# Graph attention kernel: constants, edge masks and row sums moved ahead of the main slots, other key rounds and another order in the last scored slot

**Profile.** One profiled execution on the slowest core, in us unless ns is written; L12 is line 12 of the kernel. 1 busy time (PEld: TensorE's weight loads), 2 busy tenths in 40 slices (PEclk: granted clock), 3 DMA queues, 4 the chain that ended last, 5 costly groups with the idle time before them and its releaser, 6 DMA issues.

```text
span 1800.7 us, 44640 instructions
## 1 busy us (share of the span) xinstructions
PE 1760.4 (98%) x14472; PEld 1595.1 (89%) x14472; DVE 1113.4 (62%) x1812; ACT 947.5 (53%) x1655; POOL 777.2 (43%) x691
## 2 busy tenths in 40 slices
PE   8999999979999999999999999999999999999997
PEld 5899999968988988888888889988888888998885
DVE  2667776866666666666666666666666666666532
ACT  2344444445555555555555555555555555555543
POOL 0444443214444444444444444444444444444444
PEclk9999999979999999999999999999999999999998
DMA  6133334466656554655555556556564655556421
GB/s 212 47 85 85 92 103 111 122 150 168 169 145 171 150 170 135 172 153 155 154 155 157 161 149 188 152 156 169 151 172 143 164 156 155 153 155 182 129 79 57
DMA packets 291516, 258.07 MB, mean 143 GB/s; under 512 B 105968, under 2 KB 221936, under 8 KB 291312
## 3 DMA queue, kind: packets, MB, share of 16 engines
q1 hardware_dynamic: 277920, 244.97, 48.8%
q10 hardware_dynamic: 13392, 10.51, 1.8%
HBM read 199.25 MB, written 56.10 MB: 142 GB/s over the span
## 4 chain that ended last, share of the span: by engine, by line
PE 91%; SPq 2%; issue 2%; DMA 2%; DVE 1%; ACT 1%; POOL 1%; POOLq 0%; ACTq 0%; DVEq 0%
PE bank L1664 29%; PE bank L1678 20%; PE low_banks L939 10%; PE low_banks L1638 9%; PE bank L1699 9%; PE bank L939 5%; PE bank L1691 4%; PE bank L1658 2%; PE bank L486 2%; SPq L1354 1%; PE bank L1706 1%; PE low_banks L462 0%; DMA stage<-in_L_cond_Wq 0%; SPq L658 0%; PE bank L502 0%
## 5 line engine op out<-in xcount | busy, mean ns | idle before, releaser
L1664 PE MATMUL bank<-kx,xt_main 128*128 128x160 f32 x4096 | 599.9, 300 | 0.0
L1664 PEld LDWEIGHTS bank<-kx,xt_main 128*128 128x128 f32 x4096 | 575.8, 191 | 3.0
L1504 POOL TENSOR_TENSOR res<-res,xk 128x512 f32<-128x512 f32 x128 | 163.7, 1279 | 451.5 <-ACT res L1543 451.5
L1561 ACT ACTIVATE wtt<-bank 128x384 f32<-128x384 f32 (+1 forms) x256 | 109.8, 429 | 432.5 <-PE bank L1691 432.5
L1397 DVE TENSOR_TENSOR sc<-bank,masks 128x320 f32<-128x320 f32 x256 | 125.7, 491 | 328.2 <-PE bank L1664 326.2
L1548 ACT ACTIVATE kx<-low_banks 128x1920 f32<-128x1920 f32 (+5 forms) x201 | 306.3, 1524 | 37.4 <-PE low_banks L1638 37.3
L1486 POOL TENSOR_TENSOR sc<-sc,mx 128x640 f32<-128x640 f32 x128 | 160.1, 1272 | 301.5 <-DVE mx L1409 301.5
L1678 PE MATMUL bank<-ws_h,xh_main 128*128 128x512 f32 x512 | 222.1, 434 | 3.5 <-DVE res L1423 3.4
L1638 PE MATMUL low_banks<-key_tile,a_rows 32*128 32x160 f32 (+3 forms) x4288 | 202.8, 315 | 6.4 <-ACT kx L1548 5.8
L1678 PE MATMUL bank<-ws_h,xl_main 128*128 128x512 f32 x512 | 204.7, 400 | 0.0
L1678 PE MATMUL bank<-ws_l,xh_main 128*128 128x512 f32 x512 | 203.2, 397 | 0.0
(11 more groups left out here) (146 smaller groups left out, 2937.6 us busy)
## 6 DMA issues: line engine op xcount, KB each, us to landing
rows_main<-in_x SPq DMA_DIRECT2D x256, 128.0 KB, 3.7
xs<-in_x SPq DMA_DIRECT2D x64, 512.0 KB, 4.7
xk<-in_x SPq DMA_DIRECT2D x64, 512.0 KB, 3.7
res<-c_dram SPq DMA_DIRECT2D x64, 512.0 KB, 5.4
out<-res SPq DMA_DIRECT2D x128, 256.0 KB, 3.4
adj<-in_mask_BxSxSx_ik SPq DMA_DIRECT2D x32, 440.0 KB, 5.3
adj<-in_mask_BxSxSx_ik SPq DMA_DIRECT2D x128, 110.0 KB
vbd<-v_dram SPq DMA_DIRECT2D x768, 10.0 KB
```

The lines of the kernel that those rows point to most:

```text
L1504: pool.tensor_tensor(res[:, p.par, b, :], res[:, p.par, b, :], xk[:, p.par, b, :], ALU.add).then_inc(res_ready, 1)
L1664: mm = nc.tensor.matmul(dst, xt[:, j, p.ring + b, :], kx[:, t.par, :, 2 * j:2 * j + 2, w * NG:w * NG + NG] .rearrange("p r c m -> p c r m" ...
```

**Timings so far.**

| what | value |
|---|---|
| median of three runs | 1803.17 us (1800.65 to 1807.22) |
| profiled execution, its span | 1803.32 us, 1800.7 us |
| busy share of the span: TensorE, VectorE, ScalarE, GpSimd | 98%, 62%, 53%, 43% |
| TensorE in the chain that ended last | 91% |
| TensorE busy from 360 to 400 us | 27.1 us of 40 |
| TensorE busy from 1770 to 1801 us | 18.6 us of 31 |
| granted TensorE clock, whole span | 0.99 |
| granted TensorE clock, 365 to 375 us; 1780 to 1785 us | 0.50; 0.50 |

**Computes.**

```python
# x (128,128,512), cond (128,512), adj (128,128,128,11); H=16, dh=32, 20 keys
row_zero = x.sum(-1) == 0
q_exp = where(row_zero[..., None], 0, cond[:, None, :])
self_feat = concat([x, q_exp]) @ W_self.T + b_self
output = self_feat
for d in range(2):
    A = (adj if d == 0 else swapaxes(adj, 1, 2))[:, :, :20, :]
    mask, label = A.sum(-1) > 0, A @ w_bias + b_bias
    kv = self_feat[:, :20]
    q, k = self_feat @ Wq[d].T + bq[d], kv @ Wk[d].T + bk[d]      # split by head
    w = softmax(where(mask, q @ k.T / sqrt(dh), -9e15) + label)   # per head
    output += (w @ kv) @ Wout[d] + bout[d]                        # per head
out = x + relu(output)
```

**Modification.** In the key stage the row sums for the zero test are no longer eight fp32r products per half: GpSimd adds the four chunks, and one fp32 product sums them over the partitions. In the last half the constants are turned after the fourth value and stored among the value stores; pair 0's constants are loaded before the last value's store. The first edges and the row sums of pair 0 are loaded one half sooner, and its row sums, zero flags and second mask are computed in the key stage. The edge mask is written over the edge counts, so each count waits for the mask before it. Windows of two batches generate their keys in one round of eight units and those of four or six batches in two rounds of four, where all had three rounds. In slot 0 the scores of pair 0 come ahead of the mask's transpose. In the last slot that scores, both self features run whole, the first in a bank of its own ahead of the older pair's values. The diff, cut to its core:

```diff
+        def store_constants(n):
+            sp.wait_ge(z_turned, n + 1)
+            for r in range(NQ):
+                for e in range(2):
+                    o = Q * r + ZQ * e
+                    sp.dma_start(v["z_dram"][e, :, :, r, bass.ds(n * HALF, HALF)]
+                                 .rearrange("h p (q i) -> q (h p) i", i=Q), zt[o:o + MQ]).then_inc(z_stored, 16)
...
                 for s in k_stored:
                     sp.wait_ge(s, 16 * C)
                 v["early_loads"](sp)
-            if last:
-
                 sp.wait_ge(pe_feat, C * HALVES)
                 sp.wait_ge(f_low, C * HALVES)
                 v["late_loads"](sp)
             for m in range(NK):
                 d, c = m // C, m % C
+                if last and m == NK - 1:
+                    v["first_constants"](sp)
...
+                if last and m == 3:
+                    store_constants(n)
             if last:
                 v["first_loads"](sp)
-            sp.wait_ge(z_turned, n + 1)
-            for r in range(NQ):
-                for e in range(2):
-                    o = Q * r + ZQ * e
-                    sp.dma_start(v["z_dram"][e, :, :, r, bass.ds(n * HALF, HALF)]
-                               .rearrange("h p (q i) -> q (h p) i", i=Q),
-                                 zt[o:o + MQ]).then_inc(z_stored, 16)
+            else:
+                store_constants(n)
...
-            if last:
-                v["early_mask"](dve)
...
-            turn_constants(n)
+                if last and m == 3:
+                    turn_constants(n)
+                if last and m == 4:
+                    v["early_weights"](dve)
+                if last and m == 5:
+                    v["early_mask"](dve)
+            if last:
+                v["early_flags"](dve)
+            else:
+                turn_constants(n)
...
+        def add_chunks(n, par):
+
+            pool.wait_ge(x_turned, C * n + C)
+            if due(n):
+                pool.wait_ge(pe_sum, n)
+            for j in range(1, C):
+                if j > 1:
+                    pool.wait_ge(chunks_added, (C - 1) * n + j - 1)
+                pool.tensor_tensor(chunk_sum[:], x_cols(xt, 0, par) if j == 1 else chunk_sum[:], x_cols(xt, j, par),
+                                   ALU.add).then_inc(chunks_added, 1)
...
             if not tail:
+                add_chunks(n + 2, par)
                 x_lows(n + 2, par)
+            elif not last:
+                pool.wait_ge(pe_feat, C * HALVES)
+                v["early_clear"](pool)
             constants_low(n)
 
+        add_chunks(0, 0)
...
+        add_chunks(1, 1)
...
-                if m == 5:
+                if m == (2 if last else 5):
                     constants_high(n)
+            if tail and not last:
+                v["early_sums"](act)
...
         def sums(n, par):
 
-            pe.wait_ge(x_low, C * n + C)
-            for j in range(C):
-                for k, part in enumerate((xh, xl)):
-                    mm = nc.tensor.matmul(slot_bank(1 - par, SUM_SLOT), ones[:], x_cols(part, j, par),
-                                          start=(j == 0 and k == 0), stop=(j == C - 1 and k == 1))
-            mm.then_inc(pe_sum, 1)
+            pe.wait_ge(chunks_added, (C - 1) * (n + 1))
+            nc.tensor.matmul(slot_bank(1 - par, SUM_SLOT), ones[:].bitcast(F32), chunk_sum[:],
+                             start=True, stop=True).then_inc(pe_sum, 1)
 
         def features(n, par, jo):
+
+            if jo == 0:
+                pe.wait_ge(x_low, C * n + C)
...
-    mk = sb("mk", [P, N], F32)
...
+    def closing(p):
+        return isinstance(p.k, int) and p.n == PAIRS - 1
+
+    def out_bank(p, b):
+
+        return bank[5 - AGES * PAIRS % 2] if closing(p) and b == 0 else OUT
...
+    def rounds(t):
+
+        if isinstance(t.k, int):
+            lo, hi = window(t)
+            if hi - lo == 2:
+                return (tuple(range(2 * C)),)
+            if hi - lo < WIN:
+                return (tuple(range(C)), tuple(range(C, 2 * C)))
+        return ROUNDS
+
+    def gone(t):
+
+        if isinstance(t.k, int):
+            return sum(len(rounds(Pair(u // 4, u % 4))) for u in range(min(t.n, PAIRS + AGES - 1)))
+        return NR * t.n - 4
+
+    def round_at(t, place):
+        n = len(rounds(t))
+        return {1: (0, None, None), 2: (0, None, 1), 3: (0, 1, 2)}[n][place]
...
+        if d == 1:
+            dve.wait_ge(m_done[0], g + 1)
+        elif due(g):
+            dve.wait_ge(m_done[1], g)
...
-        nc.vector.tensor_scalar(mk[0:R, 0:X], cn[0:R, 0:X], 0.0, MASKED, ALU.is_le, ALU.mult).then_inc(masked, 1)
+        nc.vector.tensor_scalar(cn[0:R, 0:X], cn[0:R, 0:X], 0.0, MASKED, ALU.is_le, ALU.mult).then_inc(masked, 1)
...
+    def early_flags(dve):
+        dve.wait_ge(set_once, 3)
+        nonzero_rows(dve, Pair(0, 0))
+        count_and_weigh(dve, 0, 1)
+        total_and_mask(dve, 0, 1)
+
+    def row_sums(act, p):
+        act.wait_ge(xs_loaded, 16 * p.n + 16)
+        if p.back(1).real():
+            act.wait_ge(nz_ready, 2 * p.n)
+        for b in range(2):
+            nc.scalar.activation(xs[:, b, :], xs[:, b, :], ACT.Copy, accum_out=sums[:, b:b + 1]).then_inc(summed, 1)
+
+    def early_sums(act):
+        row_sums(act, Pair(0, 0))
+
+    def early_clear(pool):
+        pool.memset(nzm[:], 0.0).then_inc(set_once, 1)
+        pool.wait_ge(set_once, 1)
+        for b in range(2):
+            pool.memset(nzm[:, :, ZK * b:ZK * b + 2], 1.0).then_inc(set_once, 1)
...
+    def first_constants(sp):
+
+        sp.wait_ge(v["z_stored"], 16 * 2 * NQ * 2 * v["KBLOCKS"])
+        sp.wait_ge(zc_cleared, 1)
+        load_constants(sp, Pair(0, 0))
...
-                elif t.n < 2:
-                    sp.wait_ge(zc_cleared, t.n + 1)
-                load_constants(sp, t)
+                elif t.n == 1:
+                    sp.wait_ge(zc_cleared, 2)
+                if not (isinstance(t.k, int) and t.n == 0):
+                    load_constants(sp, t)
...
                     sp.wait_ge(cleared, 1)
+                    for s in v["v_stored"]:
+                        sp.wait_ge(s, 32 * DIRS * C * v["KBLOCKS"])
...
             g = edge_group(t if t.c % 2 == 0 else t.back(1))
-            if has_edges(g) and (due(g) or t.c % 2):
+            if has_edges(g) and due(g):
...
-        def keys_out(t, j):
-            act.wait_ge(pe_gen, NR * t.n + 1 + j)
-            lo, hi = window(t)
-            nc.scalar.activation(taken(t, j, lo, hi), generated(j, lo, hi), ACT.Copy).then_inc(gen_taken, 1)
+        def keys_out(t, place):
+            g = round_at(t, place)
+            if g is None:
+                return
+            act.wait_ge(pe_gen, gone(t) + 1 + g)
+            nc.scalar.activation(taken(t, g), generated(t, g), ACT.Copy).then_inc(gen_taken, 1)
...
-            if nxt.real():
-                row_sums(nxt)
+            if nxt.real() and not (isinstance(nxt.k, int) and nxt.n == 0):
+                row_sums(act, nxt)
...
-                if due(n):
+                if closing(p):
+                    if b == 0:
+                        pe.wait_ge(s_added, 4 * PAIRS - 1)
+                    else:
+                        pe.wait_ge(out_taken, n - 1)
+                elif due(n):
                     pe.wait_ge(out_taken, n)
...
+        def last_scored(t):
+
+            soft, late = t.back(3), t.back(4)
+            scores(t, 3)
+            self_features(soft, 0, range(0, C))
+            turn_weights(late, 1, 0)
+            turn_weights(late, 1, 1)
+            values(late, 1)
+            self_features(soft, 1, range(0, C))
+            turn_weights(soft, 0, 0)
+            turn_weights(soft, 0, 1)
+            values(soft, 0)
...
+            if soft.n == PAIRS - 1:
+                last_scored(t)
+                return
...
+            if t.n == 0:
+                scores(t, 0)
...
-            if t.real():
+            if t.real() and t.n > 0:
                 scores(t, 0)
```

More of the change, by code:

```diff
@@ L141, in build @@
         with ExitStack() as third:
-            windowed, early_loads, late_loads, first_loads, early_turn, early_mask = window_loop(nc, scope(third)[0], sem, bank, low_banks, locals())
+            (windowed, early_loads, late_loads, first_loads, first_constants, early_turn, early_weights, early_mask,
+             early_flags, early_sums, early_clear) = window_loop(nc, scope(third)[0], sem, bank, low_banks, locals())
         with ExitStack() as keyed:
@@ L154, in build @@
             bk_s = sb("bk_s", [P, DIRS * C], F32)
+            chunk_sum = sb("chunk_sum", [P, HALF], F32)
             cq = sb("cq", [P, DIRS * C, B], F32)
@@ L591, in keys_and_values @@
     zt = sb("kv_zt", [P, NK * 4 * ZQ // Q, Q], F32)
+    chunk_sum = v["chunk_sum"]
     loaded, x_turned, x_high, x_low = v["kv_loaded"], v["kv_turned"], v["kv_high"], v["kv_low"]
@@ L595, in keys_and_values @@
     pe_sum = sem("kv_pe_sum")
+    chunks_added = sem("kv_chunks_added")
     nz_done = sem("kv_nz_done")
```

(77 more changed lines are left out.)

**Effect.** About level: a run takes 0.48% less time than it did.

The changed kernel takes 1794.77 us in the median (1792.33 to 1796.8) against 1802.8 us: 8.0 us less. The ratio over all executions is 0.9952, 95% interval 0.9941 to 0.9964, which is 0.48% or 8.7 us. That is faster, but just short of the 0.5% forecast, and well short of the 20 us; 1794.77 us lies 0.8 us above the range that was stated. The profiled execution of the changed kernel took 1795.76 us, that of before 1803.32 us.

A forecast was written before the change was run, and what follows sets the result against it. TensorE was taken to bound nearly the whole span (98% busy). Row sums 7.2, way in 6.5 and way out 6.5 us sum to 20 us: 1803 - 20 = 1783 us, 8 in 10 between 1775 and 1794.

The forecast's parts named there:

- the 0.5% forecast: Whole kernel: faster by over 0.5%, chance 0.86; within 0.5%, 0.10; slower, 0.04.
- the 20 us: Whole kernel: the summed gain of row sums 7.2, way in 6.5 and way out 6.5 us.
- 13 us for the rest: Outside the row sums: 6.5 us from the way in and 6.5 us from the way out.
- Row sums: Key stage: one fp32 product replaces eight one-pass products, saving 0.9 us in each of eight halves, 7.2 us in all.
- the price of the fp32 product: Key stage row sums: one fp32 product of 320 columns costs about 0.27 us, in place of 1.18 us.
- Way in: Before the main slots: pair 2's row-sum load leaves around 373, giving 5 us, fewer key rounds 1.5; 6.5 us.
- Way out: Last slot: self products fill TensorE's softmax wait, 5.5 us leave the path, about 1 from the clock; 6.5 us.
- the claim that 5.5 us leave the path: Last slot: self products in their own bank fill the wait for a softmax, taking 5.5 us off the path.
- the microsecond that the forecast put down to it: Way out: about 1 us of the 6.5 us gain comes from the clock.
- The strongest way to the other side: Steady slots: moved loads and mask waits cost TensorE 0.4 us in each of 64, 26 us, giving 1809; slower 0.04.

**Why the prediction was right in its direction and wrong in its size.**

The main cause of the measured 8.0 us (8.7 us by the ratio): about half is the row sums of the key stage, where one fp32 product takes the place of eight one-pass ones in each half. Alone on the kernel before they took it to 0.9973 (4.9 us). The other half is all the rest of the change together: with the sums put back as they were, it took 0.9974 (4.7 us). Each of the two is uncertain by some 2 us, and no run divides the rest further. Forecast were 7.2 us for the sums and 13 us for the rest: the direction was right, the shortfall of 12 us lies in a price read wrong and in two stretches, the way into the steady slots and the way out, that gave little of what they were to give.

- **Row sums, 7.2 us forecast, 4.9 measured.** The step that failed is the price of the fp32 product, 0.27 us for 320 columns. It was worked out from a row of 16 fp32 instructions of 160 columns in 2.17 us, taken as 16 products. The source issues eight products there (two batches, four chunks): the profile lists an fp32 product as two instructions. The same shows after the change, 16 instructions of the sums' line for eight halves. So a product of 160 columns costs 0.27 us, one of 320 columns about 0.54 (an estimate), and a half saves 1.18 - 0.54 = 0.64 us, not 0.9. The traces bear it out: from its first row-sum product to its last product the key stage became 5.1 us shorter (295.0 to 289.9), eight times 0.64. The Trainium skill, FP8 and Floating Point Precision, section TensorE Precision Notes, gives true fp32 as four passes through the array; the trace comes near it, with 0.54 / 0.147 = 3.7 against a one-pass product.
- **Way in (from the key stage's last product to the first scores of slot 3), 6.5 us forecast, none of it in the trace.** The forecast was that earlier constants and an earlier row-sum load of pair 2 would carry through to the slots. The loads did come sooner: the constants were read at 363.13 us (372.99 before), and the load of pair 2 left at 375.52 (378.55 before, about 373 forecast), so its sums were taken 4.3 us sooner. The slots did not: slot 3 began at 404.8 us in both traces, with a key stage that had ended 4.8 us earlier. The failed step is that this load sets the way in, with the silent one that the work behind it keeps its length. VectorE writes pair 2's flags behind the scores of pair 0 in slot 1 and 2.18 us of transposes: at 386.53 us before, and at 386.34 with the load sooner. Those scores began 2.2 us sooner, at 379.50 us instead of 381.65, but took 4.29 us instead of 2.33, and so ended when they had ended before.
- **Why they took longer.** TensorE had waited in the way in of the kernel before as well: 12.3 us, for ScalarE's copies of the keys, where it now waited 10.0 us, three times, for the flags, 2.2 for the constants and 2.8 for the keys. The granted clock of the whole way in was 0.77 before and 0.76 after; what changed is the work that met the low level of 0.5. From 376 to 391 us 0.66 was granted (0.88 before), and the first three groups of scores took 3.64, 4.29 and 3.80 us, where before they took 3.50, 2.33 and 2.33. With unread products put into those waits, the same scores took 2.34, 2.33 and 2.34 us, the flags of pair 2 came at 383.78 us though the key stage had ended 2.0 us later, and the way in took 41.9 us instead of 49.7. That shows the cause for these two executions; over many, the filled kernel's 0.9945 and the changed kernel's 0.9952 are not told apart, so how much of the gain the clock takes on average stays open. The Trainium skill, TensorE: Matmul & The Clock Gate, section Part 1: The HAM clock gate, says that throttled is the default and activity releases it; the trace agrees as far as it goes: behind a wait of 3.99 us for pair 1's flags the scores took 4.29 us, and with TensorE busy for 4.60 of the 5 us from 373 to 378 us in the filled kernel they took 2.33.
- **What holds the flags of pair 1 back.** Its row-sum load left at 366.8 us, where it had left at 366.6 before, since SyncE sent it behind all value stores, at some 0.37 us each. Sent right behind the last constants' store (357.0 us) it let slot 3 start 4.0 us sooner, in one execution, in which VectorE's hold was shorter as well. VectorE's mask operation, held for 4.17 us by GpSimd's clears, stood on the chain of waits too, but without the hold slot 3 came only 0.9 us sooner.
- **Way out (from the end of the last scores to the end of the last values), 6.5 us forecast; 3.6 us in the changed kernel's trace, of which the order of the last slot is some 0.7 us.** With the old order put back, the kernel stood at 0.9953 against 0.9952. The failed step is the claim that 5.5 us leave the path. The first batch's self products do run in the softmax's wait, at full clock; but the second batch's, 3.07 us, now stand ahead of the first batch's values instead of behind them, and the older pair's values, whose transposes queue behind the first self products, start 5.3 us after the last scores instead of 3.9. Most of the 3.6 us is the clock, 0.94 granted instead of 0.78, and that is a matter of chance, as was the microsecond that the forecast put down to it: in another execution of the same code 0.79 was granted, the second self products took 5.20 us, and the way out 22.2 us instead of 19.4. At like clock the new order took 21.1 us and the old one 21.8 (0.84), or 22.2 and 22.9 (0.78 to 0.79).
- **The strongest way to the other side did not come.** The shared count buffer and the moved loads were to cost each slot 0.4 us at worst. The steady slots, from slot 3 to the middle of slot 61, took 1266.8 us against 1269.7, of which 1.9 us is a single stretch of before. The last 1.0 us recurs: two slots take 43.47 to 43.48 us in all six traces that have the changed slots, and 43.50 in the kernel before and with the sums alone. Which part of the change gives it no run shows.

**What to carry to other kernels.**

Before a product is priced from a count in a profile row, that count is set against the calls in the source: an fp32 product may be listed as several instructions. A transfer brought forward pays only if nothing else ends as late and what follows it keeps its speed: here sums taken 4.3 us sooner moved the flags by 0.2, since VectorE came to them behind scores that took 4.3 us at a low granted clock instead of 2.3. Two traces of a stretch are compared at like granted clock before their difference is put down to the code. An entry on the chain of waits is not what its removal gives: 4.1 us on the chain were worth 0.9, since SyncE's queue of stores was next.

**What the runs showed of the hardware that was not expected.**

A VectorE operation on 128x80 elements took 4.17 us while GpSimd cleared a tile: it started at 356.39 us, 0.28 us into the first clear, and ended at 360.56 with the second one (357.21 to 360.51); held apart from the clears it took 0.19 us. In two other executions, with the row-sum load sent sooner and with the old order of the last slot, it ended with the first clear, after 0.98 and 0.94 us. A reduction begun during the same kind of clears was not held (1.62 us at 358.70 us with the load sent sooner, 1.61 at 362.22 in the changed kernel, where no clear ran). The Trainium skill, SBUF — State Buffer, section Who interferes with whom, has VectorE and GpSimd share a port pair as an exclusive lock, which `tensor_scalar` can enter and `tensor_reduce` on this chip cannot; the trace agrees on both.
